# A layer with sixteen experts: keys later in the routing stage, and the experts' sums kept in two tables

**Trace summary.** How to read it: one execution, slowest core, us unless ns; L and a number is a source line. 1 busy time by engine, 2 the same in 40 slices (tenths; PEclk the granted TensorE clock), 3 DMA queues, 4 the chain that set the end, 5 groups by cost and what they waited for, 6 DMA issues and landing times.

```text
span 169.2 us, 3124 instructions
## 1 busy us (share of the span) xinstructions
PE 152.4 (90%) x1005; PEld 134.3 (79%) x1005; DVE 108.7 (64%) x317; ACT 74.6 (44%) x227; POOL 98.1 (58%) x127
## 2 busy tenths in 40 slices
PE   7987797999998999999989999999899999999450
PEld 5556676999886889988779988978898987999340
DVE  1887998587863387799695769638942225920680
ACT  3034437676467984557483543633422354100000
POOL 8675699782237318897653995576523333306930
PEclk9999999999999999999999999999999999999967
DMA  5999969691014657486557487593832222378067
GB/s 151 344 369 338 568 223 346 202 284 28 2 16 114 196 150 187 133 198 140 153 108 188 133 192 142 126 205 128 190 37 31 35 31 31 31 215 280 5 236 260
DMA packets 25507, 28.53 MB, mean 169 GB/s; under 512 B 4114, under 2 KB 24563, under 8 KB 25460
## 3 DMA queue, kind: packets, MB, share of 16 engines
q1 hardware_dynamic: 21042, 22.90, 43.1%
q0 software_dynamic: 3072, 4.33, 15.5%
q10 hardware_dynamic: 1378, 1.12, 2.1%
HBM read 21.64 MB, written 8.79 MB: 180 GB/s over the span
## 4 chain that ended last, share of the span: by engine, by line
DMA 38%; issue 16%; POOL 15%; DVE 13%; PE 11%; ACT 2%; POOLq 1%; DVEq 1%; SPq 0%
DMA ysum<-eo,idx 32%; POOL xg L426 6%; POOL ysum L434 3%; DMA x_all<-ysum 3%; PE bank L247 3%; DVE st L671 3%; POOL xn_all L465 3%; PE bank L249 2%; PE bank L248 2%; DMA x_all<-in_x 2%; DVE xn_all L980 1%; POOL wqt L416 1%; DMA rows<-wd 1%; DVE xt_all L701 1%; DVE mv L674 1%
## 5 line engine op out<-in xcount | busy, mean ns | idle before, releaser
L434 POOL DMA_INDIRECT ysum<-eo,idx x16 | 31.6, 1975 | 33.4 <-DMA ysum<-eo,idx 22.2
L247 PE MATMUL bank<-wkvr_s,xt_all 128*128 128x256 f32 (+1 forms) x96 | 29.9, 311 | 6.9 <-DVE xt_all L701 3.7
L248 PE MATMUL bank<-wkvr_s,xt_all 128*128 128x256 f32 (+1 forms) x96 | 27.7, 288 | 0.0
L249 PE MATMUL bank<-wkvr_s,xt_all 128*128 128x256 f32 (+1 forms) x96 | 27.6, 288 | 0.0
L247 PEld LDWEIGHTS bank<-wkvr_s,xt_all 128*128 128x128 f32 x96 | 18.6, 194 | 8.5 <-DVE xt_all L701 4.7
L1173 PE MATMUL bank<-xgt,wgu 128*128 128x128 f32 (+1 forms) x192 | 24.0, 275 | 0.0
L1173 PEld LDWEIGHTS bank<-xgt,wgu 128*128 128x128 f32 (+1 forms) x192 | 22.4, 187 | 0.1
L426 POOL DMA_INDIRECT xg<-rows,idx x16 | 17.3, 1084 | 8.4 <-issue 4.0
L247 PE MATMUL bank<-xt_all,sw_s 128*128 128x512 f32 (+1 forms) x48 | 21.0, 438 | 0.0
L248 PE MATMUL bank<-xt_all,sw_s 128*128 128x512 f32 (+1 forms) x48 | 18.9, 394 | 0.0
L249 PE MATMUL bank<-xt_all,sw_s 128*128 128x512 f32 (+1 forms) x48 | 18.9, 393 | 0.0
(11 more groups left out here) (167 smaller groups left out, 352.5 us busy)
## 6 DMA issues: line engine op xcount, KB each, us to landing
wgu<-in_w_gu SPq DMA_DIRECT2D x16, 368.0 KB
rows<-xn_all SPq DMA_DIRECT2D x4, 512.0 KB, 6.8
wdn<-in_w_dn SPq DMA_DIRECT2D x16, 128.0 KB
x_all<-ysum SPq DMA_DIRECT2D x4, 512.0 KB, 7.2
x_all<-in_x SPq DMA_DIRECT2D x3, 512.0 KB, 7.2
trg<-in_trig SPq DMA_DIRECT2D x1, 1024.0 KB, 7.5
out<-xn_all ACTq DMA_DIRECT2D x4, 256.0 KB, 3.7
out<-xn_all SPq DMA_DIRECT2D x4, 256.0 KB, 3.1
```

The lines of the kernel that those rows point to most:

```text
L247: nc.tensor.matmul(dst, lt_hi, r_hi, start=start, stop=False)
L248: nc.tensor.matmul(dst, lt_hi, r_lo, start=False, stop=False)
L249: return nc.tensor.matmul(dst, lt_lo, r_hi, start=False, stop=stop)
L434: nc.gpsimd.indirect_dma_start(out=ysum, out_offset=bass.IndirectOffsetOnAxis(ap=idx[:, e:e + 1], axis=0), in_=eo[:, e % G, :], in_offset= ...
```

**Timings so far.**

| what | value |
|---|---|
| median of three runs | 172.38 us |
| profiled execution, its own time | 171.0 us |
| its span | 169.2 us |
| mean granted TensorE clock | 0.983 |
| busy: TensorE, VectorE, GpSimd, ScalarE | 152.4, 108.7, 98.1, 74.6 us |
| indirect scatters (L434) | 16, 31.6 us of GpSimd's time |

**Modification.** Experts with an even number now add to `ysum[0]`, which starts as `x`, and odd ones to `ysum[1]`, which starts as zeros that SP's queue writes after the load of expert 3. A scatter waits for the one two experts before. At the end both tables are read: the even one into the space of `x_all`, the odd one into that of `vr_all`, each in four parts. GpSimd adds tiles 8 to 11 and 4 to 7 of both tables (16 operations on one tile), VectorE groups 3 and 0 of both (4 operations on four tiles).

The order of the front changes too: keys start after the values of tile 7; the fold of their weights moves from before tile 0 to tiles 4 and 5; the statistics of tiles 6 and 7 come before the loop; the preparation of the shared weights moves to tiles 9 to 12. The shares of group 2 are computed and written apart from those of group 3. GpSimd prepares the query weights before the expert loop, VectorE their bias too. In the expert loop the shared expert's rounding comes before an expert's own silu and product. The mixing matrix of a sequence has both halves in one bank and is rounded in one operation. Unit 16 comes before `mixing(1, 0)`.

The diff, without context lines and with eight leading blanks less:

```diff
@@ -38,7 +38,7 @@
-KEY_STEPS = ((), (), (0,), (), (1,), (), (2,), (), (3,), (4,), (), (5,), (6,), (), (), (7,))
+KEY_STEPS = ((), (), (), (), (), (), (), (0,), (1,), (2,), (3,), (4,), (5,), (6,), (), (7,))
@@ -53,7 +53,7 @@
-M_BANK = ((6, 7), (4, 0))
+M_BANK = (7, 4)
@@ -100,7 +100,8 @@
-ysum = nc.dram_tensor("ysum", (TOKENS + CAP, D), F32, kind="Internal").ap()
+ysum = [nc.dram_tensor(n, (TOKENS + CAP, D), F32, kind="Internal").ap() for n in ("ysum_a", "ysum_b")]
@@ -125,11 +126,12 @@
-k_all = yin = x_all
+k_all = x_all
+yin = (x_all, vr_all)
@@ -221,13 +224,13 @@
-y_in, out_sent = sems("y_in", GROUPS), sems("out_sent", 2 * GROUPS)
+y_in, out_sent = [sems("y_in_a", GROUPS), sems("y_in_b", GROUPS)], sems("out_sent", 2 * GROUPS)
-ysum_v = ysum.rearrange("(t p) d -> p t d", p=P)
+ysum_v = [y.rearrange("(t p) d -> p t d", p=P) for y in ysum]
@@ -283,10 +286,10 @@
-    sp.dma_start(ysum[0:TOKENS, :], x_rows).then_inc(ysum_set, 16)
+    sp.dma_start(ysum[0][0:TOKENS, :], x_rows).then_inc(ysum_set, 16)
-    sp.dma_start(ysum[TOKENS:TOKENS + CAP, :], zero[:, 0:D]).then_inc(pads_saved, 16)
+    sp.dma_start(ysum[0][TOKENS:TOKENS + CAP, :], zero[:, 0:D]).then_inc(pads_saved, 16)
@@ -297,10 +300,12 @@
+    sp.dma_start(ysum_v[1], zero[:, 0:D].unsqueeze(1).to_broadcast([P, TILES + 1, D])).then_inc(pads_saved, 16)
-    sp.wait_ge(wd_done, 1)
-    sp.dma_start(rows_v[:, 2 * G:TILES, D:ROW], wd[:, 2 * G:TILES, :]).then_inc(wd_saved, 16)
+    for g in (2, 3):
+        sp.wait_ge(wd_done, g - 1)
+        sp.dma_start(rows_v[:, g * G:g * G + G, D:ROW], wd[:, g * G:g * G + G, :]).then_inc(wd_saved, 16)
@@ -312,15 +317,16 @@
-    sp.wait_ge(scat_done, 16 * E)
-    for g in (2, 3, 0, 1):
-        sp.dma_start(yin[:, g * G:(g + 1) * G, :], ysum_v[:, g * G:(g + 1) * G, :]).then_inc(y_in[g], 16)
+    for k in range(2):
+        sp.wait_ge(scat_done[k], 16 * E // 2)
+        for g in (2, 3, 0, 1):
+            sp.dma_start(yin[k][:, g * G:(g + 1) * G, 0:D], ysum_v[k][:, g * G:(g + 1) * G, :]).then_inc(y_in[k][g], 16)
-            sp.wait_ge(ot_dve, 1)
+            sp.wait_ge(ot_dve, 4)
-            sp.wait_ge(ot_pool, 2 * G + t - G + 2)
+            sp.wait_ge(ot_pool, 2 * G + t + 2)
@@ -428,11 +434,12 @@
+        k = e % 2
-        if e:
-            pool.wait_ge(scat_done, 16 * e)
-        nc.gpsimd.indirect_dma_start(out=ysum, out_offset=bass.IndirectOffsetOnAxis(ap=idx[:, e:e + 1], axis=0),
-                                     in_=eo[:, e % G, :], in_offset=None, compute_op=ALU.add).then_inc(scat_done, 16)
+        if e >= 2:
+            pool.wait_ge(scat_done[k], 16 * (e // 2))
+        nc.gpsimd.indirect_dma_start(out=ysum[k], out_offset=bass.IndirectOffsetOnAxis(ap=idx[:, e:e + 1], axis=0),
+                                     in_=eo[:, e % G, :], in_offset=None, compute_op=ALU.add).then_inc(scat_done[k], 16)
@@ -443,12 +450,13 @@
-    pool.wait_ge(pads_saved, 32)
+    pool.wait_ge(pads_saved, 48)
-    pool.wait_ge(wd_saved, 32)
+    pool.wait_ge(wd_saved, 48)
+    query_weights()
@@ -456,21 +464,24 @@
-        if e == 2:
-            query_weights()
-    def add_y(t):
-        pool.wait_ge(y_in[t // G], 16)
-        nc.gpsimd.tensor_tensor(sh[:, t, :], sh[:, t, :], yin[:, t, :], ALU.add).then_inc(ot_pool, 1)
+    def add_y(k, t, before):
+        pool.wait_ge(y_in[k][t // G], 16)
+        if before:
+            pool.wait_ge(ot_pool, before)
+        nc.gpsimd.tensor_tensor(sh[:, t, :], sh[:, t, :], yin[k][:, t, 0:D], ALU.add).then_inc(ot_pool, 1)
-    for t in range(2 * G, TILES):
-        add_y(t)
+    for t in range(2 * G, 3 * G):
+        add_y(0, t, 0)
+    for t in range(2 * G, 3 * G):
+        add_y(1, t, t - 2 * G + 1)
-        add_y(t)
+        add_y(0, t, 2 * G)
+    for t in range(G, 2 * G):
+        add_y(1, t, 2 * G + t - G + 1)
@@ -510,7 +521,7 @@
-    def exps(a, b, k):
+    def exps(a, b):
@@ -533,23 +544,25 @@
-        if t == 0:
+        if t == 1:
+            hi_pair(1)
+        elif t and t % 2 == 0 and t // 2 + 1 < TILES // 2:
+            hi_pair(t // 2 + 1)
+        if t == 5:
-        if t == 2:
-            keep_keys(0)
-        if t % 2 == 0 and t // 2 + 1 < TILES // 2:
-            hi_pair(t // 2 + 1)
-        for i in KEY_STEPS[t] if t != 2 else ():
+        for i in KEY_STEPS[t]:
-        if t == 5:
+        if t == 10:
-            exps(0, 2 * G, 0)
+            exps(0, 2 * G)
+        if t == 12:
+            exps(2 * G, 3 * G)
-    exps(2 * G, TILES, 1)
+    exps(3 * G, TILES)
@@ -595,7 +608,7 @@
-            act.wait_ge(scat_done, 16 * (e - G + 1))
+            act.wait_ge(scat_done[e % 2], 16 * ((e - G) // 2 + 1))
@@ -609,12 +622,10 @@
-    def mix_hi(b, c):
+    def mix_hi(b):
-        act.wait_ge(m_done, b * DC + c + 1)
-        if c == 0:
-            act.wait_ge(mb_done, b + 1)
-        nc.scalar.activation(m_s[:, b, c, 0, :], bank[M_BANK[b][c]][:, 0:D], ACT.Copy).then_inc(m_hi, 1)
+        act.wait_ge(mb_done, b + 1)
+        nc.scalar.activation(m_s[:, b, :, 0, :], bank[M_BANK[b]][:, :].rearrange("p (c n) -> p c n", c=DC), ACT.Copy).then_inc(m_hi, 1)
@@ -636,13 +647,11 @@
-        if e == 12:
-            mix_hi(0, 0)
-        silu(e)
+        silu(e)
-            mix_hi(0, 1)
+            mix_hi(0)
@@ -652,9 +661,8 @@
-    mix_hi(1, 0)
-    mix_hi(1, 1)
+    mix_hi(1)
@@ -746,9 +754,9 @@
-        n, k = b - a, 0
+        n, k = b - a, a // G - 2
-        dve.wait_ge(exp_done, 2)
+        dve.wait_ge(exp_done, k + 2)
@@ -808,32 +816,37 @@
-    dve.wait_ge(kq_in, 16)
-    dve.wait_ge(sv_done, 4)
-    fold(1, slice(VR, VRK), bank[4])
-    dve.wait_ge(sv_done, 5)
-    fold(0, slice(VR, VRK), bank[5])
+    stats(6, 8)
-        if t == 0:
+        if t in (0, 2):
+            stats(8 + t, 10 + t)
+        if t == 3:
+            dve.wait_ge(cst_in, 32)
+        if t == 4:
+            dve.wait_ge(kq_in, 16)
+            dve.wait_ge(sv_done, 5)
+            fold(1, slice(VR, VRK), bank[4])
+            fold(0, slice(VR, VRK), bank[5])
+            stats(12, 14)
+        if t == 5:
+            stats(14, 16)
-        if t == 3:
-            dve.wait_ge(cst_in, 32)
-        if t < 5:
-            stats(6 + 2 * t, 8 + 2 * t)
-        if t == 4:
+        if t == 9:
-        if t == 7:
+        if t == 12:
+        if t == 13:
+            weights(2 * G, 3 * G)
-    weights(2 * G, TILES)
+    weights(3 * G, TILES)
@@ -852,6 +865,7 @@
+    query_bias()
@@ -920,20 +934,21 @@
-        dve.wait_ge(m_done, b * DC + 1)
-        row = bank[M_BANK[b][0]][0:1, 0:D]
+        dve.wait_ge(m_done, b * DC + 2)
+        row = bank[M_BANK[b]][0:1, 0:D]
-    def mix_lo(b, c):
-        dve.wait_ge(m_hi, b * DC + c + 1)
-        nc.vector.tensor_tensor(m_s[:, b, c, 1, :], bank[M_BANK[b][c]][:, 0:D], f(m_s[:, b, c, 0, :]), ALU.subtract).then_inc(m_lo, 1)
+    def mix_lo(b):
+        dve.wait_ge(m_hi, b + 1)
+        nc.vector.tensor_tensor(m_s[:, b, :, 1, :], bank[M_BANK[b]][:, :].rearrange("p (c n) -> p c n", c=DC), f(m_s[:, b, :, 0, :]),
+                                ALU.subtract).then_inc(m_lo, 1)
-    dve.wait_ge(pads_saved, 32)
+    dve.wait_ge(pads_saved, 48)
@@ -945,18 +960,14 @@
+        if q is not None:
+            shared_lo(q)
+        gated(e)
-            mix_lo(0, 0)
-        gated(e)
-        if q is not None:
-            shared_lo(q)
-        if e == 12:
-            mix_lo(0, 1)
+            mix_lo(0)
-        if e == 1:
-            query_bias()
@@ -965,33 +976,41 @@
+    shared_lo(10)
+    shared_mid(11, unit_bank(E))
-    shared_lo(10)
-    mix_lo(1, 0)
-    shared_mid(11, unit_bank(E))
-        if t >= 2 * G:
-            dve.wait_ge(ot_pool, t - 2 * G + 1)
+        if t in range(2 * G, 3 * G):
+            dve.wait_ge(ot_pool, G + t - 2 * G + 1)
-    mix_lo(1, 1)
+    def add_y(k, g):
+        grp = slice(g * G, g * G + G)
+        dve.wait_ge(y_in[k][g], 16)
+        nc.vector.tensor_tensor(sh[:, grp, :], sh[:, grp, :], yin[k][:, grp, 0:D], ALU.add).then_inc(ot_dve, 1)
-    for t in range(2 * G):
+    mix(0)
+    mix_lo(1)
+    for t in range(1, 2 * G):
-    for n in (17, 18):
-        dve.wait_ge(ot_pool, G + 2 * (n - 16))
-        keep(n)
+    add_y(0, 3)
+    dve.wait_ge(half_done, G)
+    add_y(0, 0)
+    dve.wait_ge(ot_dve, 1)
+    add_y(1, 3)
+    dve.wait_ge(ot_dve, 3)
+    keep(17)
+    keep(18)
-    dve.wait_ge(y_in[0], 16)
-    dve.wait_ge(half_done, G)
-    nc.vector.tensor_tensor(sh[:, 0:G, :], sh[:, 0:G, :], yin[:, 0:G, :], ALU.add).then_inc(ot_dve, 1)
+    add_y(1, 0)
@@ -1096,15 +1115,14 @@
-        if t == 0:
+        if t == 1:
+            turn_pair(1)
-        if t == 2:
-            keys(0)
-        if t % 2 == 0 and t // 2 + 1 < TILES // 2:
+        if t and t % 2 == 0 and t // 2 + 1 < TILES // 2:
-        for i in KEY_STEPS[t] if t != 2 else ():
+        for i in KEY_STEPS[t]:
@@ -1202,14 +1220,14 @@
-        dst = bank[M_BANK[b][c]][:, 0:D]
+        dst = bank[M_BANK[b]][:, c * D:(c + 1) * D]
-        pe.wait_ge(m_lo, DC * (b + 1))
+        pe.wait_ge(m_lo, b + 1)
```

(11 more changed lines are left out.)

5 lines of the change are left out of this document (3 added, 2 removed).

**Estimate beforehand.** TensorE was taken to pace the expert loop, with the front and the table-waiting end also counting. Gains 2.0 + 0.1 + 0.4 + 3.0 = 5.5 from profiled 171.0 give 165.5, forecast put at 166.2, range 162.8 to 170.3 us.

**Effect.** New time over old: 0.950, so faster.

The changed kernel takes **163.44 us** (163.23 to 163.51, four runs) against 172.45 us (170.6 to 172.52, four runs) of the kernel before: ratio 0.950, 95% interval 0.944 to 0.956. Its profiled execution took 163.36 us, with a span of 161.4 us and a mean granted clock of 0.994. The kernel before has slower and faster executions: its 49 runs beside the experiments, on three chips, lie between 167.0 and 173.7 us with a median of 169.6, so its four here are among the slow ones, and against a usual execution the change is worth some 6 us (ratio 0.964, an estimate across chips) and not 9.

A forecast was written before the change was run, and what follows sets the result against it.

The forecast's parts named there:

- Front: Stretch until the first gather: values of tile 15 end 2.0 us sooner, smaller shares save about 0.1.
- Zeros: Writing the new table's zeros before the shares: cost 0 us, bounds 0 and 2, landing at 43 to 44.
- Loop: Expert loop, TensorE's work unchanged: fewer waits of weight loads gain 0.4 us, bounds −0.5 and 1.5.
- End: After the last scatters: even table read sooner, GpSimd becomes last, gain 3.0 us, bounds 0.5 and 4.0.
- The 160.5 forecast for VectorE's end: At the end, VectorE's additions, keeps and mixes alone, from 149.6, finish at about 160.5 us in times of before.
- Exclusion: At the end, VectorE's and GpSimd's additions exclude each other, stretching GpSimd's to 1.6 us; without it 1.0 us less.
- Sum: Whole kernel: gains of front, shares, loop and end total 5.5 us, from the profiled 171.0 to 165.5.
- Rivals: Whole kernel: end gains nothing (0.13), front gains nothing (0.12), both gains vanish (0.06), slower through the zeros (0.07).
- The end gains nothing: Rival for the end: two tables cost as much in transfers and additions as they bring; 169.2 us, chance 0.13.

The follow-up runs named there:

- e11: Changed kernel with the key-weight fold before the tile loop again and statistics of tiles 6 and 7 inside it: 165.13 us.
- e10: Kernel before with only the new list of key steps (keys start after the values of tile 7): 171.4 us, where before took 169.2.
- e8: Changed kernel with the zeros of one table written a second time after the first have landed: 171.5 us.
- e3: Changed kernel with an expert's silu and product before the shared expert's rounding again: 164.51 us, ratio 0.976 to before.
- e12: Kernel before with GpSimd's weights of keys and values ahead of that step's scatter instead of behind it: 167.58 us, ratio 0.994.
- e2: Kernel before with the two tables alone (zeros, scatters by turns, additions), old order kept: 166.67 us, ratio 0.985.
- e1: Changed kernel with a single table, no zeros and the old kernel's end, new order kept: 164.85 us, ratio 0.975 to before.
- e4: Changed kernel with TensorE's wait for the output matrix's low half at expert 12 instead of 14: 167.18 us.
- e5: Changed kernel with GpSimd's query weights back inside the expert loop at e = 2: 166.84 us, ratio 0.981 to before.
- e13: Changed kernel, both tables kept, but each scatter also waits until the one before it has landed: 169.19 us, ratio 1.002 to before.
- e9: Changed kernel with VectorE's four additions left out, so parts of the output miss the experts' sums: 162.37 us.

**Why the prediction was right, and where it was off.**

- **Front, 2.0 + 0.1: measured 2.34.** The mechanism is as forecast: tiles 8 to 11 at 18.5 (forecast 18.2), values 8 at 25.0 (24.4), values 15 ended at 38.3 (38.0), gather at 46.5 (46.7). e11 shows the cause, e10 that the list of keys alone does not move values 8 forward. The sum fits better than its parts: values 15 gained 1.7 and not 2.0, and the path behind them 0.6 and not 0.1. Of that, 0.24 are the smaller operations for the shares, and the rest is the writing of the shares, which held the gather before and does not now (it is released by `idx`).
- **Zeros, 0: right.** They landed at 43.1 (forecast 43 to 44). e8 shows what they would cost if exposed.
- **Loop, 0.4: measured 2.08, the term that was mis-sized**, beyond its upper bound of 1.5. The rows named 2.5 us of waits of weight loads, and the loop gained nearly all of it. I took off for a silu that might come late for `down`; it did not. Three causes stood behind the two long steps. The rounding order gave 0.54 and 0.58 us (e3). In the old order VectorE's wait for `wtok` cost 0.30 and 0.57 (e12), which makes up the 0.83 and 1.15 that the steps gained. The 0.30, from 6 to 7, came from the query weights, which the change moves ahead of the loop: the tables alone leave it (e2). The 0.57, from 12 to 13, came from the scatter that waits for the one before it: the tables alone remove it (e2). In the new order, with 5.8 us of such waits, the two steps are only 0.02 and 0.21 longer (e1), so the causes are not independent. The prediction said that the scatters cost something only where they lag behind the loop; they also held what was queued behind them on GpSimd. Keeping the wait at 12 (e4) or the query weights in the loop (e5) would have cost 3.7 and 3.4.
- **End, 3.0: measured 3.4, in part by luck.** GpSimd is last, as forecast: 162.7 less the shift of 4.4 is 158.3, measured 158.37. But the gain is counted from an end of before in which a read took 1.6 us longer than in three other traces with one table. Against a usual end the same kernel gains 1.8, below the forecast. What I did not see is which half of the table change pays: e13. The 160.5 forecast for VectorE's end needs additions of 1.55 us, not the 1.1 taken for GpSimd's sum (with 1.1 the listed terms give 158.7); measured are 1.21 to 1.66 each, and an end of 156.40 + 4.42 = 160.8.
- **Exclusion: as large as read.** GpSimd's addition takes 1.33 us beside VectorE's and 0.655 without (e9), and a rounding of 96x512 on VectorE takes 1.21 us under GpSimd's addition and 0.69 in e1. The Trainium skill ("SBUF — State Buffer", section "SBUF: two separate sides") says that whichever of the two starts first holds the shared ports for its whole instruction while the other is blocked. The trace agrees.
- **Sum, 5.5: measured 7.64** in profiled time; 1.7 of the missing 2.1 are the loop. Without before's slow read it is 6.0: the loop's 1.7 above and the end's 1.2 below the forecast then largely cancel. The time of 163.4 lies in the range of 162.8 to 170.3, near its lower end. (The best ends listed add up to 8.1 and not 8.2, which changes nothing.)
- **Rivals.** None came. "The end gains nothing" is what e13 shows when only one scatter is in flight, and the zeros are exposed only when another 2 MB is written behind them (e8).

The Trainium skill ("DMA: Bandwidth & Descriptors", section "Rules for kernel authors") says that an accumulating DMA reads its destination and writes it later, so that another one's result in between is lost, and that one must wait for the earlier one. That is why a second scatter in flight needs a second table; no run here shows the loss.
